# Scatter in shares, row products in the ramp, w_in in PSUM and an earlier split of w_down in a DiT block

### What does this kernel compute?

```python
sa, ca, ga, sb, cb, gb = split((silu(c) @ wmod), 6)
ga, gb = sign(g) * max(|g|, 0.25)                 # for each of the two
h = layernorm(x) * (1 + ca) + sa
x = x + ga * causal_attention(h, W_attn) @ W_proj.T          # attention 1, 16 heads of 16
h = layernorm(x) * (1 + cb) + sb
attn = causal_attention(rmsnorm(h, ln1_w), Wq, Wk, Wv) @ Wo.T  # attention 2
mod = 0.1 * tanh(attn @ A)
g = rmsnorm(h, ln2_w)
gate = silu(g @ W_in.T + mod * (g @ A) @ B)
up = g @ W_up.T
x = x + gb * (h + (gate * up) @ W_down.T)
```

### What was edited?

- The scatter of heads is made in shares (heads 0 to 3, 4 to 7, 8 to 15) with a semaphore each; the host permutes the first chunk's weights so that four heads' rows lie regularly. In the first share the middle part of the queries goes through GpSimd's queue.
- The row products (`rows`) leave the front of TensorE's program for the ramp of attention 1, where they replace `keep_warm`, and go to banks 2 and 3.
- W_in, W_up and W_down are loaded in halves, placed between the maxima's transfers; half of W_in stays ahead of the scatter. `wo` has a semaphore of its own.
- The quotients of a unit are spread over three places of VectorE's program.
- W_in's products are made straight in the banks of the last stage; `gate` is no longer copied out and laid back.
- W_down is scaled and split in four pieces in attention 1, its low part's subtraction too.
- After the silu, VectorE makes the products and low parts, ScalarE the high parts; GpSimd does none of it. The down products alternate between high and low parts.

```diff
-EARLY_PIECES, PIECE_START = 7, 4
-EARLY_FFN, FFN_RAMP, FFN_STEPS = 3, (2, 5, 8, 11), (1, 4)
-WDOWN_STEPS = (9, 11, 13, 15)
+EARLY_PIECES, PIECE_START = 3, 4
+EARLY_FFN, FFN_RAMP = 2, (2, 6, 10)
+FRONT_WARM, ROW_ITEMS, WARM_ITEMS, NORM_WARM = (26, 4, 8), (1, 3, 5, 7), (42, 46), (2, 4)
+WDOWN_STEPS = (32, 34, 36, 38)
...
+HARD, SOFT = ((0, 0), (0, 1), (1, 0)), ((0, 2), (1, 1), (1, 2))
+HARD_SOON, SOFT_SOON = ((0, 0), (1, 0)), ((0, 1), (0, 2), (1, 1), (1, 2))
...
+        self.shares = [(0, 0, UH), (0, 1, UH), (1, 0, HC)]
+        self.share_of = (0, 1, 2, 2)
...
-            sp.dma_start(win_whole[:, :, :], by_rows(win_t)).then_inc(win_landed, 16)
-            scatters(first)
-            for dst, src in ((ln_w[:, :, :], ln), (a_raw[:, :, :], a_mat.rearrange("(k p) r -> p k r", p=P)),
-                             (wo_sb[:, :, :], by_rows(wo))):
+            for dst, src in ((ln_w[:, :, :], ln), (a_raw[:, :, :], a_mat.rearrange("(k p) r -> p k r", p=P))):
                 sp.dma_start(dst, src).then_inc(small_landed, 16)
+            half_load(win_whole, win_t, 0, win_landed[0])
+            for which, n in HARD_SOON:
+                scatters(first, 0, which, n)
+            for which, n in HARD:
+                scatters(first, 1, which, n)
+            for which, n in HARD[0:2]:
+                scatters(first, 2, which, n)
             maxima(first, 0)
-            sp.dma_start(wup_whole[:, :, :], by_rows(wup_t)).then_inc(wup_landed, 16)
+            scatters(first, 2, *HARD[2])
             maxima(first, 1)
+            half_load(win_whole, win_t, 1, win_landed[1])
+            maxima(first, 2)
+            half_load(wup_whole, wup_t, 0, wup_landed[0])
+            maxima(first, 3)
+            half_load(wup_whole, wup_t, 1, wup_landed[1])
...
+            maxima(first, 4)
+            half_load(wdown, wdown_t, 0, wdown_landed)
+            half_load(wdown, wdown_t, 1, wdown_landed)
...
 # GpSimd, ahead of the second layer norm
+            pool.wait_ge(wdown_landed, 32)
+            for n in range(len(WDOWN_STEPS)):
+                at = slice(2 * n, 2 * n + 2)
+                pool.tensor_tensor(wdown[:, at, :], wdown[:, at, :], mod_row[:, GB].unsqueeze(1).to_broadcast([P, 2, C]),
+                                   ALU.mult).then_inc(wdown_scaled, 1)
+            for n in range(len(WDOWN_STEPS)):
+                at = slice(2 * n, 2 * n + 2)
+                pool.wait_ge(wdown_hi_ready, n + 1)
+                pool.tensor_tensor(wdown_lo[:, at, :], wdown[:, at, :], f32(wdown_hi[:, at, :]), ALU.subtract).then_inc(wdown_ready, 1)
...
 # VectorE, after the silu
-            for p in range(FC // 2):
+            def act_whole(p):
+                at = slice(2 * p, 2 * p + 2)
                 dve.wait_ge(silu_ready, p + 1)
+                dve.tensor_tensor(gate[:, at, :], gate[:, at, :], up[:, at, :], ALU.mult).then_inc(act_ready, 1)
+
+            def act_low(p):
                 at = slice(2 * p, 2 * p + 2)
-                dve.tensor_tensor(act_hi[:, at, :], gate[:, at, :], up[:, at, :], ALU.mult).then_inc(act_hi_ready, 1)
...
+            act_whole(0)
+            for p in range(1, FC // 2):
+                act_whole(p)
+                act_low(p - 1)
+            act_low(FC // 2 - 1)
...
 # TensorE
-            row_modulations(0)
+            keep_warm(bank[2], FRONT_WARM[2])
...
-            row_modulations(1)
...
+            def ramp_rows(i):
+                if i in ROW_ITEMS:
+                    row_modulation(*divmod(ROW_ITEMS.index(i), KC))
+                elif i > ROW_ITEMS[-1]:
+                    keep_warm(PV[1], 1)
...
-            def lay_gate(p):
-                pe.matmul(ZB[p][:, :], ident[:, :], gate[:, 2 * p:2 * p + 2, :], start=True, stop=False)
+            def gate_base(p, n):
+                f = 2 * p + n
+                for n_part, (x_part, w_part) in enumerate(PARTS):
+                    for k in range(KC):
+                        pe.matmul(ZB[p][:, n * TO:(n + 1) * TO], win[:, w_part, k, f * P:(f + 1) * P], g_t[:, x_part, k, :],
+                                  start=(n == 0 and n_part == 0 and k == 0), stop=False)
```

More of the change, by code:

```diff
@@ L306, in build @@
         small_landed = sem("small_landed")
+        wo_landed = sem("wo_landed")
         wqk2_landed = sem("wqk2_landed")
@@ L309, in build @@
         b_landed = sem("b_landed")
-        win_landed = sem("win_landed")
-        wup_landed = sem("wup_landed")
+        win_landed = [sem(f"win_landed{k}") for k in range(KC)]
+        wup_landed = [sem(f"wup_landed{k}") for k in range(KC)]
         wdown_landed = sem("wdown_landed")
@@ L400, in by_rows, with scatters @@
                 return ap.rearrange("(k p) n -> p k n", p=P)
[L402 to L406, removed]
+            def scatters(A, share, which, n):
+                sp.wait_ge((A.hi_ready, A.mid_ready)[n], 2 * A.shares[share][0] + which + 1)
+                scatter(sp, A, share, which, n)
             def maxima(A, g):
@@ L445, in _ @@
                 sp.dma_start(b_raw[g * BLK:g * BLK + R, :], b_mat).then_inc(b_landed, 16)
[L446 to L450, removed]
+            maxima(first, 4)
+            half_load(wdown, wdown_t, 0, wdown_landed)
+            half_load(wdown, wdown_t, 1, wdown_landed)
+            maxima(first, 5)
+            sp.dma_start(wo_sb[:, :, :], by_rows(wo)).then_inc(wo_landed, 16)
+            maxima(first, 6)
+            maxima(first, 7)
+            for share, (hard, _) in enumerate(second.plans):
+                for which, n in hard:
+                    scatters(second, share, which, n)
             for g in range(second.groups):
@@ L485, in scatters @@
             def scatters(A):
[L486 to L489, removed]
+                for share, (chunk, _, _) in enumerate(A.shares):
+                    for which, n in A.plans[share][1]:
+                        pool.wait_ge((A.mid_ready, A.lo_ready)[n - 1], 2 * chunk + which + 1)
+                        scatter(pool, A, share, which, n)
             pool.wait_ge(mv_ready, 1)
@@ L523, in _ @@
             ins.then_inc(a_laid, 1)
[L525 to L528, removed]
+            rounded = 0
+            for w, whole, cuts in ((wqk2, wqk2_whole, 1), (wv2, wv2_whole, 0), (win, win_whole, F // T), (wup, wup_whole, F // T),
+                                   (a_parts, a_whole, 0)):
+                blocks = [(slice(k, k + 1), slice(n * T, (n + 1) * T)) for k in range(KC) for n in range(cuts)]
+                for k, cols in blocks or [(slice(0, KC), slice(0, whole.shape[2]))]:
+                    rounded += 1
+                    pool.wait_ge(w2_hi_ready, rounded)
+                    ins = pool.tensor_tensor(w[:, 1, k, cols], whole[:, k, cols], f32(w[:, 0, k, cols]), ALU.subtract)
+                ins.then_inc(w2_ready, 1)
             pool.wait_ge(w2_hi_ready, 14)
@@ L553, in _ @@
             pool.tensor_tensor(base_own[:, :, :], base_own[:, :, :], x1_own[:, :, :], ALU.add).then_inc(base_step, 1)
[L554 to L566, removed]
         @block.scalar
@@ L586, in attention @@
                         act.wait_ge(A.lo_ready, 4)
-                        for c in range(KC):
-                            act.wait_ge(A.scattered[c], 16 * SCATTERS)
-                            act.wait_ge(A.soft_scattered[c], 16 * SOFT_SCATTERS)
+                    if n in (4, 7):
+                        for share, (chunk, _, _) in enumerate(A.shares):
+                            if chunk == (n == 7):
+                                act.wait_ge(A.scattered[share], A.hard_count[share])
+                                act.wait_ge(A.soft_scattered[share], A.soft_count[share])
                     if n >= RING:
@@ L633, in _, with between @@
                 round_piece(n)
-            def between(n):
-                n = EARLY_PIECES + (n - PIECE_START) // 2 if n >= PIECE_START and (n - PIECE_START) % 2 == 0 else len(pieces)
+            act.wait_ge(rows_full, 1)
+            act.copy(mod_row[:, 0:2 * C], ROWS[0][:, :]).then_inc(rows_read, 1)
+            act.wait_ge(rows_full, 2)
+            act.copy(mod_row[:, SB], ROWS[1][:, 0:C])
+            act.activation(mod_row[:, CB], ROWS[1][:, C:2 * C], ACT.Identity, bias=1.0).then_inc(rows_read, 1)
+            def between(step):
+                ahead = step - PIECE_START
+                n = EARLY_PIECES + ahead // 2 if ahead >= 0 and ahead % 2 == 0 else len(pieces)
                 if n < len(pieces):
                     round_piece(n)
+                if step in WDOWN_STEPS:
+                    act.wait_ge(wdown_scaled, WDOWN_STEPS.index(step) + 1)
+                    at = slice(WDOWN_STEPS.index(step) * 2, WDOWN_STEPS.index(step) * 2 + 2)
+                    act.copy(wdown_hi[:, at, :], wdown[:, at, :]).then_inc(wdown_hi_ready, 1)
             attention(first, between)
@@ L679, in keep_ffn, with silu @@
                     ins.then_inc(ffn_read, 1)
-            for i in range(FFN_SOON):
+            for i in range(FFN_ITEMS):
                 keep_ffn(i)
```

(77 more changed lines are left out.)

126 lines of the change are left out of this document (62 added, 64 removed).

### Where does the old version spend its time?

One profiled execution on the slowest core, in us unless ns is written; L12 is line 12 of the kernel. 1 busy time (PEld: TensorE's weight loads), 2 busy tenths in 40 slices (PEclk: granted clock), 3 DMA queues, 4 the chain that ended last, 5 costly groups with the idle time before them and its releaser, 6 DMA issues.

```text
span 164.6 us, 2960 instructions; the slowest of 8 cores (158.4 to 164.8 us)
## 1 busy us (share of the span) xinstructions
PE 140.8 (86%) x1067; PEld 88.7 (54%) x1067; DVE 106.6 (65%) x333; ACT 70.8 (43%) x138; POOL 65.5 (40%) x65
## 2 busy tenths in 40 slices
PE   7669899579858957996999959998999999979962
PEld 2265379233323434353366625996787876635751
DVE  2534319569995699489324776772987574293992
ACT  3021624750158474454681066442215669716200
POOL 8114006699991191910000341279930000460830
PEclk9975599968997895699999999999999999999999
DMA  4799905997282700000000000288100000200001
GB/s 132 187 284 309 333 22 165 259 230 185 55 266 42 218 1 1 2 1 6 2 1 4 0 0 0 72 242 228 39 1 7 3 1 21 51 0 0 2 0 64
DMA packets 11697, 14.12 MB, mean 86 GB/s; under 512 B 2306, under 2 KB 9602, under 8 KB 11682
## 3 DMA queue, kind: packets, MB, share of 16 engines
q1 hardware_dynamic: 10946, 11.97, 26.3%
q0 software_dynamic: 736, 1.97, 4.5%
HBM read 7.82 MB, written 0.26 MB: 49 GB/s over the span
## 4 chain that ended last, share of the span: by engine, by line
PE 46%; DVE 23%; DMA 17%; SPq 5%; issue 4%; ACT 3%; POOL 1%; DVEq 0%; ACTq 0%
PE bank L969 10%; PE bank L950 8%; PE bank L886 8%; DMA wrow_sb<-in_wrows 8%; PE bank L915 7%; DVE bank L721 7%; DMA kp<-probs 6%; DVE act_hi L865 3%; PE bank L953 3%; DMA qp<-mrow 3%; DVE quot L745 2%; PE bank L998 2%; SPq L394 2%; PE bank L1181 1%; DVE probs L708 1%
## 5 line engine op out<-in xcount | busy, mean ns | idle before, releaser
L593 ACT ACTIVATE probs<-bank 128x512 f32<-128x512 f32 x60 | 33.9, 599 | 28.7 <-PE bank L953 28.5
L721 DVE CUSTOM_DVE_ANT_0 bank<-bank,past_all 128x384 f32<-128x384 f32 (+2 forms) x64 | 29.5, 514 | 9.6 <-PE bank L915 9.6
L904 PE MATMUL bank<-ones_bf 128*128 128x512 bf16 x77 | 24.8, 433 | 3.2 <-DVE mcol L721 1.3
L915 PE MATMUL bank<-kp,qp 96*128 96x384 bf16 (+2 forms) x64 | 17.6, 340 | 6.6 <-DVE mcol L721 3.7
L953 PE MATMUL bank<-future,ident_bf 128*128 128x128 bf16 (+1 forms) x128 | 20.4, 213 | 0.0
L721 DVE CUSTOM_DVE_ANT_0 bank<-bank,past_own 128x512 f32<-128x512 f32 (+3 forms) x32 | 14.7, 519 | 7.9 <-PE bank L915 7.9
L950 PE MATMUL bank<-qp,kp 98*128 98x384 bf16 (+2 forms) x64 | 17.8, 325 | 2.1 <-DMA qp<-mrow 1.9
L969 PE MATMUL bank<-probs,vaug 128*32 128x256 f32 (+5 forms) x256 | 18.2, 401 | 0.0
L915 PEld LDWEIGHTS bank<-kp,qp 96*128 96x128 bf16 x64 | 5.7, 107 | 18.2 <-issue 9.5
L904 PEld LDWEIGHTS bank<-ones_bf 128*128 128x128 bf16 x77 | 8.2, 111 | 12.1 <-issue 3.6
L953 PEld LDWEIGHTS bank<-future,ident_bf 128*128 128x128 bf16 x128 | 12.8, 102 | 2.1 <-issue 0.9
(11 more groups left out here) (143 smaller groups left out, 269.2 us busy)
## 6 DMA issues: line engine op xcount, KB each, us to landing
kp<-probs POOLq DMA_DIRECT2D x12, 128.0 KB, 3.9
kp<-probs SPq DMA_DIRECT2D x12, 128.0 KB, 4.1
qp<-probs SPq DMA_DIRECT2D x10, 128.0 KB, 4.2
wqk_whole<-in_wqk_t SPq DMA_DIRECT2D x2, 512.0 KB, 9.3
wrow_sb<-in_wrows SPq DMA_DIRECT2D x1, 1024.0 KB, 12.6
win_whole<-in_win_t SPq DMA_DIRECT2D x1, 1024.0 KB, 11.3
wup_whole<-in_wup_t SPq DMA_DIRECT2D x1, 1024.0 KB, 7.1
wdown<-in_wdown_t SPq DMA_DIRECT2D x1, 1024.0 KB, 7.3
```

The source lines that it names most:

```text
L593: act.activation(probs[:, n % RING, :], bank[2 + n % 3][:, :], ACT.Exp, scale=SCALE).then_inc(A.exp_done, 1)
L721: ins = dve.tensor_tensor_reduce(seen, seen, past[:, T - width:T], 1.0, NEG, ALU.add, ALU.max, mcol[:, g % 2, place:place + 1])
L904: pe.matmul(to[:, :], ones_bf[:, :], ones_bf[:, :].unsqueeze(1).to_broadcast([P, T // P, P]), start=True, stop=True)
L915: mm = pe.matmul(MAX[i % 3][row:row + rows, at:at + width], queries(A)[0:KROWS, h, q:q + rows], kp[0:KROWS, h, 0:width], start=True, stop= ...
```

### How fast was the old version?

| what | value |
|---|---|
| time, median of three | 170.49 us |
| profiled execution: its own time, span of its slowest core | 166.61 us, 164.8 us |
| PE, DVE, ACT, POOL busy | 86%, 65%, 43%, 40% of the span |
| chain that ended last, by engine | PE 46%, DVE 23%, DMA 17%, SPq 5%, issue 4% |
| first copy of a query's high part (ACT) begins | 23.21 us |
| last quotient of attention 2 (DVE, 128x128) | 0.30 us |
| POOL scaling wdown, then its low part | 4.59 us, 4.54 us |

### What was predicted before the run?

The prediction took the path's waits, not a full engine, as the bound: -3.5 - 4 + 1.5 - 2.5 - 2.5 - 1 + 2.5 = -9.5 us, from 170.5 to 161 us, range 156 to 166.5.

### What happened to the run time?

Faster: a run takes 10.3% less time than it did.

The changed kernel takes 150.62 us (median of four runs, 149.67 to 151.88) against 169.64 us (167.14 to 172.5) for the kernel before; the ratio is 0.897, 95% interval 0.883 to 0.911. The profiled execution took 150.3 us, its slowest core 148.3 us.

What follows compares the result with a forecast made beforehand.

Steps and rivals of the forecast that it cites:

- front: Start of the kernel: with row products moved into the ramp, query and key products begin near 16.4 us, about 3.5 us less.
- the wait for the scatter: Attention 1, chunk 0's scatter: a first share of half the data, issued ahead, and less queued load save 4 us.
- waits for later shares: After the first share of the scatter: some of the 4 us saved there returns, 1.5 us.
- long quotient: End of attention 2: the 3.06 us quotient beside GpSimd's wdown_lo should take 0.3 us, 2.5 us less.
- the products that laid `gate` back in PSUM: Attention 2: these four products go and w_in's products fill slots beside waits, 1 us less.
- silu to result: Last stage: VectorE's act_hi and gate product stretch beside GpSimd; alternating products and subtractions, ScalarE rounding, save about 2.5 us.
- takes the price: Attention 1: about 9 us of GpSimd wdown work beside VectorE's maxima, and half loads between transfers, cost 2.5 us more.
- The strongest way to the other side: Attention 1: GpSimd's 9 us stretch it by nearly their length, shares save nothing; near 169 us; within 2% given 0.11.

### Why was the prediction wrong?

The forecast was 161 us, range 156 to 166.5, faster. It was faster, by 17 us at the ratio of 0.897 where 9.5 were forecast, and 150.6 us lies below the range.

The median core (of each event's start the median of eight cores) gives its first result 15.3 us earlier. Stretch by stretch, forecast and measured between the two kernels (us):

| stretch | forecast | measured |
|---|---|---|
| front, up to the first copy of a query's high part | -3.5 | -5.0 |
| from there to the first maximum product: the wait for the scatter | -4 | -3.5 |
| from there to the first exponential: waits for later shares | +1.5 | +0.2 |
| rest of attention 1 | +2.5 | -0.9 |
| attention 2 up to its first maximum product | none | -2.5 |
| attention 2 behind it: long quotient, and the products that laid `gate` back in PSUM | -3.5 | -1.4 |
| silu to result | -2.5 | -2.2 |

Two steps failed. The forecast that attention 1 "takes the price" had the wrong sign, 3.4 us off, and the scatter of attention 2 was left out, 2.5 us. The waits for later shares and the front were mis-sized by 1.3 and 1.5 us, and the forecast for attention 2 behind its first maximum product was 2.1 us too good.

The main cause of the gain is the scatter of queries and keys in shares, so that the first four heads' scores can begin when a quarter of the data has landed. With that alone put back to two shares, the kernel took 158.88 us, and its median core gave the first result at 151.76 us where the changed kernel, traced once more on another chip, gave it at 142.25: 9.5 us (8.4 against its first trace). That is more than the 5.8 us of the table's second, third and fifth rows, because the other parts of the diff lean on the shares. The row products now stand in the ramp, where behind a wait the first of them ran at the fallen clock, 1.06 us each instead of 0.59, and twelve feed-forward products fewer stand ahead of the scatter of attention 2, where with two shares TensorE was idle for 1.7 to 2.9 us, in the kernel before for 0 to 1.3, in the changed one for at most 0.2. The 1.5 us forecast as returned by waits for later shares did not return: with two shares the ramp to the first exponential took 1.5 us more than with three, not less. And most waits for a transfer were paid twice, since TensorE's granted clock fell behind them: in one core 0.66 in the 10 us around the wait of attention 1 with two shares, 1.00 with three, and twelve products in 2.86 us instead of 1.63 in attention 2. In two of the eight cores the clock did not fall behind the wait in attention 2.

The step "attention 1 takes the price" forecast 2.5 us for nine microseconds of GpSimd work on w_down beside VectorE's maxima. From first maximum product to the second norm the median core went from 54.9 to 54.1 us. The parts: the w_down work does cost, 1.3 us (52.29 us without it against 53.55; 1.0 by the medians of each core's own stretch), but two parts of the diff that the prediction never priced give back as much: spreading the quotients over three places gives 0.9 us, and cutting GpSimd's other subtractions from 128x2048 to 128x512 gives 0.4 us in six of eight cores (0.95 by the medians of the events, two cores at a lower clock among them). Each was measured by undoing it alone. These parts come out even or nearly so; what gave the rest of the 0.8 us is open. VectorE's maxima themselves, which read PSUM, are not stretched by GpSimd: in the changed kernel those of 128x512 took 0.71 us with a GpSimd operation beside them and 0.70 to 0.71 without. Only the quotient, with both inputs in SBUF, was held, 1.84 us before, about 1.0 after, 0.42 with no GpSimd operation beside it.

The front, forecast at 3.5 us from the load of the row weights and four row products, was right in its mechanism and too small: the query products began 4.1 us earlier, and the first copy came 5.0 us earlier. The prediction did not price the thirteen more keep_warm products. With the row products alone put back the median core lost 2.5 us, with both 3.6 us. With the warm products alone as before the median core lost nothing, but the kernel took 153.0 us (ratio 0.917, interval 0.911 to 0.924). In its traced execution two cores had a clock of 0.52 in 10 to 20 us, and their query products began at 17.7 and 18.0 us instead of 14.7. The thirteen more don't keep every core at full clock: in the changed kernel three of eight show 0.66 to 0.83 there, and their query products began at 16.0 to 17.8 us.

The long quotient near the end was forecast at 2.5 us. The duration fell from 3.06 to 0.30 us, but most of it was hidden: the last products ended meanwhile, and from their end to the last transpose every core took 0.8 us before and 0.1 after. With w_down split late again, the cores whose clock did not fall lost 0.9 to 2.2 us there. Of attention 2's 1.4 us behind its first maximum product this leaves some 0.6 for the four laid gates, forecast at 1 us; no run took that part alone, so its share stays open.

The last stage came out as forecast: 2.5 us forecast, 2.2 measured from silu to result (10.26 to 8.09 us). The first down product comes 0.65 us later behind its silu, since the high part is now a copy after the product, and the rest takes 5.97 instead of 8.79 us. This is read from the two traces; no run put the last stage back alone.

The strongest way to the other side, 169 us, rested on GpSimd stretching attention 1 by its whole length and on the shares saving nothing. Both halves fall: 1.3 us of nine, and 9.5 us lost when the shares are undone.

The undone parts, 9.5 (shares), 3.6 (front), 1.6 (w_down late, to the first result), 0.9 (quotients) and 0.4 to 0.95 us (GpSimd's pieces), and the last stage's 2.2 us make over 18, more than the 15.3 to 16.4 us between the median cores: they overlap, as a later start of one hides in another's wait. What the times gained beyond 15.3 us lies with the slowest core, and it still has a scatter wait of its own: TensorE is idle for 4.0 us ahead of its first maximum product, in the other seven for 1.1 to 1.9.

### What carries over to other kernels?

Where a chain waits for a transfer that fills a tile for all heads, cut it by what the first consumer needs, and look for the same wait in every place where the helper runs. Price a wait at the head of TensorE's work with the clock that the rows behind it show, not by its length alone; and read all eight cores, since the time is that of the slowest and a warm engine can save two cores that the median doesn't show. Here a long GpSimd operation on SBUF cost VectorE the rest of that operation when a quotient with two SBUF inputs met it (3.06 us for 0.30): cut the former, and ask whether anyone waits for the latter, for only 0.8 of those us were waited for. And before undoing one part to price it, ask which other parts of the diff lean on it.

### What did the runs show of the hardware beyond that?

VectorE's 128x128 quotient took 3.06 to 3.08 us beside a GpSimd operation of 128x2048 and 0.29 us without one, and ended within 0.2 us of GpSimd's end. Its maxima over PSUM kept their length, 0.70 to 0.71 us for 128x512 with and without GpSimd work beside them. Cutting a GpSimd subtraction of 128x2048 in four raised its time from 4.54 to 4.97 us, the scaling's from 4.59 to 5.17. The same kernel on the same chip had cores with a granted clock of 0.52 and of 1.00 in the same 10 us. Gaps ahead of the column products went with it, but not by their length alone: 1.7 us with the full clock in one core, 1.0 us with 0.52 in another. Transfers of 128 KB that scatter heads from one SBUF tile to another took 3.8 to 4.7 us in the median in attention 1 of the kernel before, and those of the changed kernel, 64 KB or 128 KB, 2.3 to 2.8.
